# A five-hop graph network on one Trainium2 core: gates move to the first hop, the relation hop builds two weighted adjacency blocks at once, and the last hop reads its blocks from DRAM

## The chip, the core and the metric

The kernel runs on one core of one Trainium2 chip. The metric is device time of one execution in microseconds. The engines that matter here are TensorE (PE in the profile, its weight loads PEld), VectorE (DVE), ScalarE (ACT), GpSimd (POOL) and SyncE (SP); DMAs are issued from SP, ACT and POOL and move their data beside the engines.

## The reference

There are 12500 nodes with 64 features and 400000 edges, sorted by destination. Every layer normalises `x`, applies ReLU to get `h`, and adds a sum over incoming edges to `x`:

```python
h = relu(layernorm(x));  x = x + segment_sum(h[src], dst)                                      # hop 0
h = relu(layernorm(x));  x = x + segment_sum((proj[etype, src] + h_bias) * att, dst) + h @ loop_w   # hop 1
h = relu(layernorm(x));  x = x + elu(A(A(h)) @ W.T + b)      # hops 2 and 3: A sums dinv * w * dinv over edges and self loops, w = edge_weight
h = relu(layernorm(x));  pa = sigmoid(edge_attr_64 @ ps_w.T)
x = x + segment_sum(pa * (h * cj)[src], dst) * ci            # hop 4
```

`proj` holds `h @ weight[r]` for 8 relations. `pa` is called the gate here: one number for each edge, made from that edge's 64 attributes.

## The kernel before

Each of the five hops is a sum over edges, done in two ways at once. The **gathered part** takes edges in groups of 640 (five times 128). For one group POOL issues five indirect DMAs (`gathers`, L551), each fetching 128 rows of the node table; DVE makes five one-hot matrices `pick` (L1108, or L1105 with the edge weight in them); PE multiplies and accumulates them (`sum_group`, L817 and a carry from the previous group, L821); ACT copies the 64-node window out (L649) and stores it (L653). The store of a group waits until the store of the group before has landed, since windows overlap. Five slots (`U`) let POOL run up to five groups ahead; DVE writes the indices for group n+5 (L1112) after group n has landed.

The **dense part** covers the nodes from the first up to a split. There the adjacency matrix is made explicitly, as blocks of 64 destination nodes by all 12544 sources. For every two nodes DVE makes one one-hot matrix of 128 columns (source row, L1133) and one of 196 columns (source column and destination, with the edge weight multiplied in, L1134). PE multiplies the two (L850); a quad is two such products, four nodes, 392 columns. ACT copies each quad into `wide` (L663). There are 16 quads to a block, at most eight ahead of PE (`RING`), and two PSUM banks (`build`).

What each hop does:

- Hop 0: 340 gathered groups; 102 blocks are built with weight one in bf16 (L1129, L1130), multiplied at once with the features in `hs` (L827) and never stored.
- Hop 1 (relations): all 625 groups are gathered, each row scaled by ACT (`scale`, L643). Beside it 128 blocks with `edge_weight` are built and stored to `a_dram` by SP (L474), 3.1 MB a block, for hops 2 and 3. Every fifth group, DVE also makes gates: a product of 128 x 1600 attributes with `ps_w` (L1050) and a row sum (L1053); ACT applies the sigmoid (L627), loads the next attributes (L628) and stores the gates twice (L631, L632).
- Hops 2 and 3 (stream): 240 groups are gathered; 64 blocks of 128 nodes are read back from `a_dram` by SP in seven tiles each (L382) and multiplied (L827).
- Hop 4: 390 groups are gathered; 78 blocks weighted with the gates are built in f32 and multiplied at once, as in hop 0. The gates' records are brought into block order at the start of hop 3.

Between hops DVE, ACT and PE normalise and project the features; that takes longest between hops 0 and 1, where `proj` is made (L790) and stored. `PHASES` lists, for each hop, how many times a loop runs, its groups and its blocks. Order on every engine is the order of the code; nothing is rescheduled.

## Time and profile before

| | us |
|---|---|
| median of 3 runs (12902.04 to 12911.27) | 12907.07 |
| profiled execution, its own time | 12927.25 |
| its span, first to last instruction | 12925.6 |
| hop 0, from 580 | 1928.00 |
| hop 0 to hop 1 | 350.00 |
| hop 1 | 4225.00 |
| hop 2, hop 3, each | 1508.00 |
| hop 4 | 2478.00 |

Stretches are cut at round times near the first and last gather of a hop; the first one leaves out setup and the first 40 or so groups of hop 0. Busy time of an engine counts a moment once, however many instructions overlap in it; the duration of one instruction includes its latency, so the distance from one start to the next is what an instruction costs in a dense row.

### The profile page before, as it was taken

Reading aid. Unit: us, or ns where it says so; the run is one execution under the profiler, and the core shown is the slowest. Engines: PE = TensorE matmul, PEld = TensorE weight load, DVE = VectorE, ACT = ScalarE, POOL = GpSimd, SP = SyncE. Lnnn points to the kernel's source line nnn. Section 1 sums busy time; section 2 is a strip of 40 time slices with the busy share of each in tenths; the row PEclk is TensorE's granted clock in tenths of the full one; section 3 lists DMA queues with packets and bytes.
Section 4 is the critical chain, followed back from the end, with each engine's and each line's share of the span. In section 5 each row is a group of like instructions: output and inputs, shape, how many; then the busy total and the mean of one; then the engine's idle time right before and its main releaser. Section 6 shows DMA issues by size and latency. Waiting matters only on the chain.

```text
span 12925.6 us, 332948 instructions
## 1 busy us (share of the span) xinstructions
PE 9330.7 (72%) x100358; PEld 7590.6 (59%) x100358; DVE 7898.6 (61%) x33887; ACT 3646.1 (28%) x10782; POOL 9136.9 (71%) x9275
## 2 busy tenths in 40 slices
PE   0788888786666666666665677767777678888887
PEld 0566666555555555555554566656667556666665
DVE  4677777658777777777776322222222377777776
ACT  0343444314444444444443000000000022222222
POOL 1677777527777777777776677767777467777776
PEclk9899999858888888888887888888888789999999
DMA  6211111235454545445455889889888511111112
GB/s 168 55 35 35 35 35 35 49 119 159 146 153 143 154 148 148 150 146 154 144 152 165 303 305 308 306 272 318 309 307 303 183 36 31 31 31 31 31 31 46
DMA packets 1141678, 1845.96 MB, mean 143 GB/s; under 512 B 514329, under 2 KB 726422, under 8 KB 1104454
## 3 DMA queue, kind: packets, MB, share of 16 engines
q1 hardware_dynamic: 427962, 1350.65, 28.9%
q0 software_dynamic: 297312, 309.50, 12.6%
q10 hardware_dynamic: 415136, 170.98, 5.3%
q8 instruction: 543, 8.90, 0.3%
q14 instruction: 725, 5.94, 0.1%
HBM read 1324.27 MB, written 542.05 MB: 144 GB/s over the span
## 4 chain that ended last, share of the span: by engine, by line
POOL 54%; issue 20%; PE 10%; DMA 7%; ACTq 3%; DVE 3%; ACT 2%; POOLq 1%; SPq 1%; DVEq 0%
POOL rows L551 54%; DMA rows<-table,idx_now 4%; PE bank L850 3%; PE bank L817 2%; DMA agg<-summed 2%; PE bank L790 1%; PE bank L827 1%; ACT rows L643 1%; PE bank L821 1%; ACTq L653 1%; DMA wide<-agg 1%; ACTq L650 1%; ACT wide L663 1%; ACTq L692 0%; PE bank L780 0%
## 5 line engine op out<-in xcount | busy, mean ns | idle before, releaser
L551 POOL DMA_INDIRECT rows<-table,idx_now x9175 | 9053.1, 987 | 3462.1 <-issue 3367.7
L850 PE MATMUL bank<-hot 128*128 128x196 f32 (+1 forms) x16448 | 3775.0, 358 | 1513.3 <-ACT wide L663 1295.5
L850 PEld LDWEIGHTS bank<-hot 128*128 128x128 f32 (+1 forms) x16448 | 2610.0, 190 | 1982.8 <-DVE hot L1134 1146.6
L827 PE MATMUL bank<-wide,hs 128*64 128x64 f32 (+1 forms) x60368 | 3495.2, 263 | 311.2 <-issue 120.9
L827 PEld LDWEIGHTS bank<-wide,hs 128*64 128x64 f32 x60368 | 2972.8, 148 | 802.0 <-issue 586.8
L663 ACT COPY wide<-bank 128x392 f32<-128x392 f32 x4928 | 2297.9, 484 | 2867.1 <-PE bank L850 2638.3
L1112 DVE COPY idx_now<-idx_all 128x5 int32 (+1 forms) x1835 | 344.8, 188 | 4021.3 <-DMA rows<-table,idx_now 4017.2
L1134 DVE TENSOR_SCALAR hot<-iota_row,rec 128x196 f32<-128x196 f32 x6592 | 2616.0, 397 | 0.0
L817 PE MATMUL bank<-rows,pick 128*64 128x64 f32 (+1 forms) x18350 | 1599.9, 241 | 1163.8 <-DMA rows<-table,idx_now 1159.2
L817 PEld LDWEIGHTS bank<-rows,pick 128*64 128x64 f32 x18350 | 1365.4, 152 | 1574.3 <-issue 1274.0
L1133 DVE TENSOR_SCALAR hot<-iota_row,rec 128x128 f32<-128x128 f32 x6592 | 1880.7, 285 | 44.8 <-issue 21.3
L649 ACT COPY summed<-bank 64x64 f32<-64x64 f32 (+1 forms) x1835 | 379.9, 207 | 3577.4 <-PE bank L821 3462.8
L643 ACT ACTIVATE rows<-rows,weight 128x64 f32<-128x64 f32 x3125 | 814.4, 336 | 1254.3 <-issue 660.4
L1105 DVE TENSOR_SCALAR pick<-iota_row,off,weight 128x64 f32<-128x64 f32 x4350 | 1088.4, 334 | 3.2 <-issue 1.7
L1129 DVE TENSOR_SCALAR hot<-iota_h,rec 128x128 bf16<-128x128 bf16 x3264 | 900.5, 280 | 57.1 <-issue 53.3
L1130 DVE TENSOR_SCALAR hot<-iota_h,rec 128x196 bf16<-128x196 bf16 x3264 | 933.4, 291 | 2.4 <-issue 0.2
L1108 DVE TENSOR_SCALAR pick<-iota_row,off 128x64 f32<-128x64 f32 x4825 | 886.8, 274 | 0.0
L821 PE MATMUL bank<-summed,carry 64*64 64x64 f32 (+1 forms) x3670 | 650.6, 262 | 0.0
L821 PEld LDWEIGHTS bank<-summed,carry 64*64 64x64 f32 x3670 | 379.4, 145 | 141.6
L1098 DVE TENSOR_SCALAR carry<-iota_col,carry_at 64x1 f32<-64x1 f32 x1835 | 365.7, 199 | 138.9 <-issue 75.6
L1050 DVE TENSOR_TENSOR attr<-attr,ps_b 128x1600 f32<-128x1600 f32 x125 | 228.0, 1824 | 165.2 <-issue 165.2
L1053 DVE TENSOR_REDUCE z<-attr 128x25 f32<-128x1600 f32 x125 | 227.7, 1821 | 4.3
(144 smaller groups left out, 1667.4 us busy)
## 6 DMA issues: line engine op xcount, KB each, us to landing
wide<-a_dram SPq DMA_DIRECT2D x896, 896.0 KB
a_dram<-wide SPq DMA_DIRECT2D x128, 1792.0 KB
a_dram<-wide SPq DMA_DIRECT2D x128, 1344.0 KB
rows<-table,idx_now POOLq DMA_INDIRECT x9175
attr<-in_edge_attr ACTq DMA_DIRECT2D x126, 800.0 KB
table<-wide SPq DMA_DIRECT2D x49, 512.0 KB, 3.2
agg<-summed ACTq DMA_DIRECT2D x1210, 16.0 KB
table<-hs SPq DMA_DIRECT2D x4, 3136.0 KB, 8.8
```

Source lines behind the costliest of these rows:

```text
L551: pool.indirect_dma_start(out=rows[:, slot, k, 0:D], out_offset=None, in_=table[h], in_offset=bass.IndirectOffsetOnAxis(ap=idx_now[:, slot ...
L643: last = nc.scalar.mul(row, row, weight[:, bass.ds(i * (g * K) + (n * K + k), 1)])
L663: nc.scalar.copy(a_blk[n % 2][:, :, 4 * j:4 * j + 4], build[j % 2][:, 0:4 * NC].rearrange("p (n c) -> p c n", n=4)).then_inc(a_there, 1)
L817: nc.tensor.matmul(acc[s % 2][0:WIN, 0:W], pick[:, n % 2, k, :], rows[:, slot, k, 0:W], start=(k == 0), stop=False)
L821: nc.tensor.matmul(acc[s % 2][0:WIN, 0:W], carry[:, slot, :], summed[:, (slot - 1) % U, 0:W], start=False, stop=True).then_inc(group_done, 1)
L827: return nc.tensor.matmul(d_acc[b][half, 0:cols], hs[:, c, :], block_c, start=(c < 2), stop=(c >= NC - 2))
L850: last = nc.tensor.matmul(build[j % 2][:, t * KEYS:(t + 1) * KEYS], hot_of[:, j % RING, t, 0:P], hot_of[:, j % RING, t, P:P + KEYS], start ...
L1105: last = nc.vector.tensor_scalar(pick[:, n % 2, k, :], iota_row[:, 0:WIN], off[:, col], weight[:, col], ALU.is_equal, ALU.mult)
L1129: nc.vector.tensor_scalar(to[:, 0:P], iota_h[:, 0:P], field(1), None, ALU.is_equal)
L1130: last = nc.vector.tensor_scalar(to[:, P:P + KEYS], iota_h[:, :], field(0), None, ALU.is_equal)
L1133: nc.vector.tensor_scalar(to[:, 0:P], iota_row[:, 0:P], field(1), None, ALU.is_equal)
L1134: last = nc.vector.tensor_scalar(to[:, P:P + KEYS], iota_row[:, :], field(0), field(3 if h == 4 else 2), ALU.is_equal, ALU.mult)
```

## The change

Gates are made in hop 0. The host lays out the attributes so that one step is 4096 edges in a 128 x 2048 tile; `gate_logits` on PE multiplies it in four products (32 output rows, 512 columns) with `ps2`, at the head of each of the 102 blocks; ACT applies one sigmoid to 128 x 512 in mid block; SP loads and stores (`gate_part`). After hop 0 SP copies the gates into overlapping rows, ACT lays them out by group with five DMAs, and the gates' records for all 128 blocks (before, 78) are built ahead of hop 1.

In hop 1, blocks are halved to 32 nodes (256 of them) and hold both weights: for every two nodes DVE makes one one-hot matrix of 128 columns and two of 196 columns, one for each weight, and PE multiplies once with 392 columns (`pair`). Four PSUM banks take the place of two, and SP stores both kinds (four DMAs for each half block).

Hop 4 becomes a stream hop like 2 and 3, with the split at 80 and 240 groups. Tiles of the stream are now read as four half blocks where there were two blocks.

```diff
-SPLIT = [64, None, 80, 80, 50]
-PHASES = [[(17, 20, 6)], [(1, 15, 6), (60, 10, 2), (1, 10, 2)], [(7, 30, 8), (1, 30, 8)], [(7, 30, 8), (1, 30, 8)], [(39, 10, 2)]]
-FLY = (0, 4)
-STREAM = (2, 3)
+SPLIT = [64, None, 80, 80, 80]
+PHASES = [[(17, 20, 6)], [(1, 15, 12), (60, 10, 4), (1, 10, 4)]] + 3 * [[(7, 30, 8), (1, 30, 8)]]
+STREAM = (2, 3, 4)
...
-        build = bank[2:4]
+        build = bank[2:6]
...
                 sp.dma_start(tile[t].rearrange("p b c n -> p b (c n)"),
-                             a_dram[q][bass.ds(i * (2 * k) + 2 * b, 2), :, at:at + LOS, :]
+                             a_dram[h == 4][q][bass.ds(i * (4 * k) + 4 * b, 4), :, at:at + LOS, :]
...
+            def gate_part(i, k, n):
+
+                sp.wait_ge(logits, i * k + (n + 1))
+                sp.dma_start(attr[:, :, :].rearrange("p q e -> p (q e)"),
+                             edge_attr[bass.ds(i * k + (n + 1), 1), :, :].rearrange("a p e -> (a p) e")).then_inc(attr_in, 16)
+                sp.wait_ge(gate_ready, i * k + (n + 2))
+                to = gate_nat.rearrange("(s q r e) -> s q r e", q=4, r=2, e=512)
+                for q in range(4):
+                    sp.dma_start(to[bass.ds(i * k + n, 1), q, :, :].rearrange("a r e -> (a r) e"),
+                                 gate_sb[32 * q:32 * q + 2, :]).then_inc(gate_stored, 16)
...
+                                        sp.wait_ge(a_there, i * (QUADS * k) + (done + PRE_THERE))
+                                        for w in range(KINDS):
+                                            for q, part in enumerate(PARTS):
+                                                sp.dma_start(a_dram[w][q][bass.ds(i * k + (k0 + b), 1), :, :, :]
...
+                    sp.wait_ge(gate_stored, 64 * (GSTEPS + 1))
+                    sp.wait_ge(attr_in, 16 * (GSTEPS + 1))
+                    sp.dma_start(by_start_gate, overlapping(gate_nat)).then_inc(gate_copied, 16)
...
+                nc.scalar.activation(gate_sb[:, :], bank[7][:, :], ACT.Sigmoid).then_inc(gate_ready, 1)
...
+            def keep_pair(i, k, n, j):
+
+                if j == 0:
+                    act.wait_ge(a_stored[n % 2], i * (32 * k) + 64 * (n // 2 + 1))
+                act.wait_ge(built, i * (QUADS * k) + (BUILT_BEFORE[1] + QUADS * n + j + 1 + PRE_BUILT))
+                nc.scalar.copy(a_half[:, n % 2, :, :, 2 * j:2 * j + 2].rearrange("p w c t -> p w t c"),
+                               build[j % 4][:, 0:4 * NC].rearrange("p (w t c) -> p w t c", w=KINDS, t=2)).then_inc(a_there, 1)
...
                 if h == 0:
+                    act.wait_ge(gate_stored, 64 * (GSTEPS + 1))
+                    for u in range(5):
+                        part = slice(u * G // 5 * GE, (u + 1) * G // 5 * GE)
+                        act.dma_start(gate_d[:, u * G // 5 * K:(u + 1) * G // 5 * K].rearrange("p (g k) -> p g k", k=K),
+                                      gate_nat[part].rearrange("(g p k) -> p g k", p=P, k=K)).then_inc(gate_laid, 16)
...
+            def gate_logits(i, k, n):
+
+                pe.wait_ge(attr_in, i * (16 * k) + 16 * (n + 1))
+                pe.wait_ge(gate_ready, i * k + (n + 1))
+                for q in range(4):
+                    last = nc.tensor.matmul(bank[7][32 * q:32 * q + 32, :], ps2[:, :], attr[:, q, :], start=True, stop=True)
+                last.then_inc(logits, 1)
+
+            def pair(i, k, n, j):
+
+                at = BUILT_BEFORE[1] + QUADS * n + j
+                pe.wait_ge(hot_ready, i * (QUADS * k) + (at + 1))
+                pe.wait_ge(a_there, i * (QUADS * k) + (at - 3 + PRE_THERE))
+                nc.tensor.matmul(build[j % 4][:, 0:2 * KEYS], hot_f[:, j % RING, 0:P], hot_f[:, j % RING, P:P + 2 * KEYS],
+                                 start=True, stop=True).then_inc(built, 1)
...
-                nc.vector.tensor_tensor(features, features, ps, ALU.mult).then_inc(prod_ready, 1)
-                dve.wait_ge(prod_ready, i * per + (n + 1))
-                dve.wait_ge(gate_ready, i * per + (n + 1))
-                nc.vector.tensor_reduce(z25[:, :], features, AX, ALU.add).then_inc(attr_used, 1)
...
+                nc.vector.tensor_scalar(to[:, 0:P], iota_row[:, 0:P], field(1), None, ALU.is_equal)
+                nc.vector.tensor_scalar(to[:, P:P + KEYS], iota_row[:, :], field(0), field(2), ALU.is_equal, ALU.mult)
+                nc.vector.tensor_scalar(to[:, P + KEYS:P + 2 * KEYS], iota_row[:, :], field(0), field(3), ALU.is_equal, ALU.mult
+                                        ).then_inc(hot_ready, 1)
```

On DVE, at the start of hop 1, these instructions stood in a row before (`attr` holds attributes, `hot` the one-hot matrices, `rec` the records of a block):

```order
L1050 TENSOR_TENSOR attr<-attr,ps_b 128x1600
L1053 TENSOR_REDUCE z<-attr 128x25
L1133 TENSOR_SCALAR hot<-iota_row,rec 128x128
L1134 TENSOR_SCALAR hot<-iota_row,rec 128x196
L1133 TENSOR_SCALAR hot<-iota_row,rec 128x128
L1134 TENSOR_SCALAR hot<-iota_row,rec 128x196
```

And after the change, at the same place on DVE:

```order
L1181 TENSOR_SCALAR hot<-iota_row,rec 128x128
L1182 TENSOR_SCALAR hot<-iota_row,rec 128x196
L1183 TENSOR_SCALAR hot<-iota_row,rec 128x196
L1181 TENSOR_SCALAR hot<-iota_row,rec 128x128
L1182 TENSOR_SCALAR hot<-iota_row,rec 128x196
L1183 TENSOR_SCALAR hot<-iota_row,rec 128x196
```

The two gate instructions are gone, and every two nodes take three instructions where they took two.

On PE, in the first 15 groups of hop 1, two neighbouring groups read like this before (`x12` and `x14` are six and seven quads, two products each):

```order
L850 MATMUL bank<-hot 128x196 x12
L817 MATMUL bank<-rows,pick 64x65 x5
L821 MATMUL bank<-summed,carry 64x65
L850 MATMUL bank<-hot 128x196 x14
L817 MATMUL bank<-rows,pick 64x65 x5
L821 MATMUL bank<-summed,carry 64x65
```

After the change, two neighbouring groups on PE at the same place read:

```order
L875 MATMUL bank<-hot 128x392 x13
L844 MATMUL bank<-rows,pick 64x65 x5
L848 MATMUL bank<-summed,carry 64x65
L875 MATMUL bank<-hot 128x392 x12
L844 MATMUL bank<-rows,pick 64x65 x5
L848 MATMUL bank<-summed,carry 64x65
```

The rows of products between two group sums keep their place, and each product is twice as wide. In the main loop of hop 1, which has 600 of the 625 groups, there are half as many between two sums, before and after alike: 6.4 on average.

## Rows read from the trace of the kernel before

**Rows 1.** Stretches: start:end, length; PE, PEld, DVE, ACT, POOL busy; clock, DMA share, GB/s.
```profile
580.00:2508.00 1928.00, 1639.55 (x24846) 1215.26 (x24846) 1402.11 (x8029) 778.95 (x1965) 1455.64 (x1531) 0.91 0.19 35
2508.00:2858.00 350.00, 270.64 (x609) 141.60 (x610) 166.45 (x393) 36.34 (x91) 30.09 (x30) 0.52 0.36 101
2858.00:7083.00 4225.00, 2746.01 (x15575) 2249.48 (x15573) 3220.95 (x13305) 1818.79 (x5886) 3261.80 (x3096) 0.83 0.50 150
7152.00:8660.00 1508.00, 1122.02 (x15552) 1033.14 (x15552) 373.43 (x1674) 79.94 (x368) 1139.50 (x1206) 0.88 0.89 305
10401.00:12879.00 2478.00, 2138.63 (x25116) 1706.12 (x25114) 1897.63 (x7722) 706.95 (x1794) 1877.29 (x1950) 1.00 0.17 31
```

**Rows 2.** Gathers on POOL in hops 1, 2 and 4: count, busy, mean ns, idle before.
```profile
L551 POOL DMA_INDIRECT rows<-table,idx_now x3096 | 3262.3, 1054 | 946.5 <-issue 911.3 <-PE bank L821 29.5 <-DVE idx_now L1112 5.8
L551 POOL DMA_INDIRECT rows<-table,idx_now x1200 | 1134.0, 945 | 452.6 <-issue 445.0 <-DVE idx_now L1112 6.4 <-PE bank L821 1.2
L551 POOL DMA_INDIRECT rows<-table,idx_now x1950 | 1877.3, 963 | 791.9 <-issue 791.9
```

**Rows 3.** DVE in hop 1 in order of time: start, duration, instruction.
```profile
5031.70 0.20 DVE L1098 TENSOR_SCALAR carry<-iota_col,carry_at 64x1 f32<-64x1 f32 x1
...
5032.70 0.15 DVE L1112 COPY idx_now<-idx_all 128x5 int32 x1
5032.77 0.27 DVE L1133 TENSOR_SCALAR hot<-iota_row,rec 128x128 f32<-128x128 f32 x1
5032.97 0.37 DVE L1134 TENSOR_SCALAR hot<-iota_row,rec 128x196 f32<-128x196 f32 x1
5033.26 0.29 DVE L1133 TENSOR_SCALAR hot<-iota_row,rec 128x128 f32<-128x128 f32 x1
```

**Rows 4.** Two gathers beside the gate products, hop 1, in order of time.
```profile
5004.61 1.82 DVE L1050 TENSOR_TENSOR attr<-attr,ps_b 128x1600 f32<-128x1600 f32 x1
...
5005.64 1.62 POOL L551 DMA_INDIRECT rows<-table,idx_now  x1 [0.30 <-issue]
...
5006.47 1.82 DVE L1053 TENSOR_REDUCE z<-attr 128x25 f32<-128x1600 f32 x1
...
5007.56 0.94 POOL L551 DMA_INDIRECT rows<-table,idx_now  x1 [0.30 <-issue]
```

**Rows 5.** PE in hop 1 in order of time; eight instructions make four products.
```profile
5026.97 2.42 PE L850 MATMUL bank<-hot 128*128 128x196 f32 x8
...
5031.28 0.80 PE L817 MATMUL bank<-rows,pick 128*64 128x65 f32 x10
...
5032.01 0.33 PE L821 MATMUL bank<-summed,carry 64*64 64x65 f32 x2
...
5032.26 1.59 PE L850 MATMUL bank<-hot 128*128 128x196 f32 x8
```

**Rows 6.** ACT's copies of two quads in hop 1, in order of time.
```profile
5035.21 0.84 ACT L663 COPY wide<-bank 128x392 f32<-128x392 f32 x2
```

**Rows 7.** SP's DMA queue in hop 2: packets, MB, share of 16 engines.
```profile
q1 hardware_dynamic: 121856, 411.07, 76.2%
```

**Rows 8.** The same queue between hops 0 and 1, where table rows are stored.
```profile
q1 hardware_dynamic: 51934, 33.60, 33.0%
```

**Rows 9.** Pieces of the chain that ended last: start, length, what.
```profile
3092.52 7.65 DMA agg<-summed
...
7073.33 9.27 DMA a_dram<-wide
```

**Rows 10.** Between hops 0 and 1: ACT's first normalising step, and a product for `proj`.
```profile
2547.17 5.43 ACT L607 ACTIVATE wide<-hs 128x6272 f32<-128x6272 f32 x1 [41.52 <-DVE hs L946]
...
2569.34 2.06 PE L790 MATMUL bank<-w_all,hot 64*128 64x512 f32 x2 [0.16 <-DVE hot L1060]
```

**Rows 11.** Issue on ACT's DMA queue, 640 pieces of 20 bytes each: min/median/max ns.
```profile
L632 ACTq DMA_DIRECT2D gate_nat<-gate x125: 378/378/851, 2840.3 to 7053.2; - x125
```

**Rows 12.** Issue on ACT's DMA queue in setup, 17600 rows of 512 bytes: start, duration.
```profile
113.36 29.32 ACTq L692 DMA_DIRECT2D by_start<-row_nat  x1
```

More of the change, by code:

```diff
@@ L444, in _ @@
                     fast = sp.value_load(flag[0:1, 0:1], min_val=0, max_val=1)
-                if h == 3:
-                    for j in range(CHG // 4):
+                if h == 1:
+                    for j in range(CH // 4):
                         sp.wait_ge(gate_back, j + 1)
@@ new lines, in pair, with quad @@
+            def pair(i, k, n, j):
[4 more added lines that the diff above has]
+                                 start=True, stop=True).then_inc(built, 1)
+            def quad(i, k, n, j):
+                at = QUADS * n + j
+                if j == 0:
+                    pe.wait_ge(a_there, i * (QUADS * k) + (at + PRE_THERE))
+                if j < QUADS - 1:
+                    for c in share(j, QUADS - 1, NC):
+                        last = product(c, n % 2, a_blk[(n + 1) % 2][:, c, :], BN)
+                if j == QUADS - 2:
+                    last.then_inc(applied, 1)
@@ L880, in _ @@
                     fast = pe.value_load(flag[0:1, 0:1], min_val=0, max_val=1)
-                if h == 3:
-                    pe.wait_ge(gate_in, 16 * CHG)
-                    for j in range(CHG // 4):
+                if h == 1:
+                    pe.wait_ge(gate_in, 16 * CH)
+                    for j in range(CH // 4):
                         if j >= 2:
```

263 lines of the change are left out of this document (128 added, 135 removed).

## The prediction

> **What bounds the kernel now.** I read the stretches first, then the gathers on POOL, then the order in time inside hop 1. The stretches [rows 1] show every hop near one pace. Each group needs five gathers on POOL, so the count of gathers over five is the number of groups in a stretch: hop 0 has 306 groups in 1928 us, 6.30 us each; hop 1 619 in 4225, 6.82; hop 2 (hop 3 is its twin) 240 in 1508, 6.28; hop 4 390 in 2478, 6.35. A gather takes 0.945 us in hop 2 and POOL then waits 0.30 for nothing that the profile shows [rows 2, 4], so five cost 6.22 us. That is the floor of every hop: POOL's idle time is "issue" almost alone, and waits for PE or DVE are about 35 us of 4225 in hop 1. A group dropped is worth about 6.3 us; a DVE or PE instruction dropped is worth nothing unless it stood in POOL's way. In hop 1 it did: a gather takes 1.054 us there, 0.963 in hop 4 [rows 2], which is 0.45 us a group.
>
> **Hop 4.** It goes from 390 groups to 240 and becomes the twin of hop 2, whose 1508 us [rows 1] is the price: the same blocks, tiles and weighted picks. Gone are 78 blocks of building, with PE busy for 2139 of 2478 us; none of that set the pace. 2478 to 1508 is **-970 us**.
>
> **Hop 1.** All 625 groups stay. DVE loses 125 products and row sums, 2 x 1.82 us each [rows 4], 455 us together, and gains a 196-column one-hot for every two nodes. One group's picks, from L1098 to the next hot instruction, cost 1.07 us; two nodes cost 0.49 us from start to start, the wide one 0.29 of it [rows 3]. The stretch says what that is under way: busy 3221 us less 451 for products is 4.47 us a group; less 1.07 it is 3.40 for 3.28 quads (2048 over 625), 0.52 for two nodes. With the third instruction at 0.30 that is 0.82. The main loop has 6.4 such in a group: 6.4 x 0.82 + 1.07 = 6.32 us, just above POOL's 6.22. The first 15 groups carry 12.8 each: 11.6 us, 174 us together, where DVE alone sets the pace.
>
> PE: the product doubles its columns. Eight instructions, four products, took 1.59 us where the clock was high [rows 5], 0.40 a product; doubled at most 0.80, so 6.4 x 0.80 + 0.98 (from L817 to the next product) = 6.1 us, and nearer 5.6 if weight loading hides better behind twice the columns. ACT: copies double in count, 6.4 x 0.42 [rows 6] = 2.7 us, beside the group's scaling, window copy and store; ACT was busy 1819 of 4225 [rows 1]. So four engines stand between 5 and 6.4 us, and POOL still ends last if DVE stays out of its way. How far it does is the uncertain price. With five gathers at 1.354 a group POOL took 6.77. The gather beside L1050 took 1.62 where the next one, beside L1053, took 0.94 [rows 4]: about 0.14 us a group that goes. What is left over the floor is 0.41, next to 3.40 us of one-hot work; with 5.25 us of it, 0.63: 6.85. From below, hop 4 pays 1.263 a gather beside the same instructions, 6.32. I take 6.8, near the row of the same hop. 610 x 6.8 + 174 = 4322, against 625 x 6.82 = 4263 now: **+59 us**. The range is 6.32 to 7.7 (rivals).
>
> The Trainium skill (SBUF — State Buffer, "Who interferes with whom") says that a VectorE operation on two SBUF tensors takes only the read interface shared with GpSimd, while building DMA descriptors needs the write side, so L1050 should not hold a gather up. By that rule the 0.14 would not return, and hop 1 would be 85 us longer than I say; the 1.62 beside 0.94 speaks against it, and I go by the rows.
>
> SP stores both kinds: a half block brings the same bytes as a block did, in four DMAs, twice as often. The last such store took 9.27 us [rows 9]; a half block lasts 16 x 6.8 / 6.4 = 17 us, so the buffer two half blocks back is free in time. ACT's wait for it costs nothing unless stores stretch beyond 17. Behind ACT's wait would stand its copies, so PE.
>
> **Hop 0.** PE gains four 512-column products at the head of each of 102 blocks. The nearest row is L790, 2.06 us for one such product [rows 10] in a stretch with clock share 0.52 [rows 1]; at 2.4 GHz half, 4.1 us for four, and less if their separate output rows overlap. PE is idle for 288 us of the stretch, 3.1 us for each of its 92 blocks. So the cost is between 0 and (4.1 - 3.1) x 102 = 100 us; I take **+20**, since POOL keeps the pace as long as PE fits, and a busier PE (clock 0.91 here, 1.00 in hop 4 with as much to do [rows 1]) may well clock higher. ACT's sigmoid and SP's five DMAs a block lie in idle time (ACT busy 779 of 1928); SP's record loads queue behind the gates' wait, with a block in hand.
>
> **Between hops 0 and 1.** ACT now issues 80000 pieces of 20 bytes before it normalises. It was idle 41.5 us there [rows 10]. By L632's 640 pieces in 0.378 us [rows 11] that is 47 us; by L692's 17600 rows in 29.3 [rows 12], 133. So +6 to +92; I take +30. The gates' records (32 gathers on POOL, idle then) lie beside the projection, but transposing and storing them comes after it, ahead of the first one-hots: +10, with POOL's five groups as cover. Sum **+40**.
>
> **Stream hops.** Tiles come in pieces of half the length, 1792 bytes for 3584. SP's queue took 0.762 x 16 x 1508 / 121856 = 0.151 us for a mean 3373 bytes [rows 7] and 0.0356 for 647 [rows 8]: about 8 ns fixed and 0.042 ns a byte, so two halves cost 5% more than a whole. The DMA share rises from 0.89 to 0.93: **0**, at most 60 us a hop. Removing the gates' record work from the start of hop 3 gives nothing that I can see.
>
> **The sum.** -970 + 59 + 20 + 40 = -851. The profiled execution took 12927 us (span 12925.6), 20 above the median; on the median's scale 12907 - 851 = 12056, say **12055**.
>
> **Rivals.** *Hop 1 gains.* With products gone POOL falls to hop 4's pace: 610 x 6.32 + 174 = 4029, 293 less than forecast, so 11760. For it: same instructions, same POOL, 0.963 a gather. Against: hop 4 has half the one-hots. Chance 0.17.
>
> *POOL is held off in hop 1.* If every gather loses what one wide one-hot occupies, 0.29 us, a group takes 5 x 1.535 = 7.68: 610 x 7.68 + 174 = 4859, so 12590. For it: gathers stretch in the hop with one-hots; against: hop 4's 0.963. Chance 0.09. The Trainium skill (SBUF — State Buffer, "Who interferes with whom") has such a rule: a two-port VectorE instruction holds the shared pair to its end and GpSimd waits in full. By that rule this rival is the likely case; hop 4's gathers beside the same one-hots agree with it little.
>
> *The chain of window stores.* A store of a group waits for the one before, and takes 7.65 us when it meets a burst of block stores [rows 9]; with its issue and copy some 8.4. Bursts of 9.3 us in 17 would hold 55% of groups: 0.55 x 8.4 + 0.45 x 6.5 = 7.6, 4810 us, so 12540. Against: ACT has slack to catch up between bursts. Chance 0.06.
>
> *Tiles bind the stream.* If a 1792-byte piece costs 0.1 us, not 0.084, a hop's tiles take 229376 x 0.1 / 16 = 1434, with the other queues 1627: three times +119, so 12410. Chance 0.05.
>
> *Slower than before.* PE stays at 1.2 GHz in hop 1. Four products took 2.42 us there [rows 5]; a wide one is two of those, 1.21, so a group is 6.4 x 1.21 + 1.96 = 9.7 us, and the first 15 take 17.4: 6179 us, so 13910. It turns slower from 8.2 us a group: 4263 + 910 - 174, over 610. For it: the share is 0.83 in hop 1 now. Against: the busier stretches have the higher shares [rows 1], and an engine that is late is never idle. Chance 0.04.
>
> **How the numbers follow.** The forecast has 0.59, with its own range 11850 to 12300 (hop 1 at 6.5 to 7.1, hop 0 and the gap at their bounds). With the gain below and most of the two 7.6 cases above, 11740 to 12600 leaves out under 0.2. Differences under 0.2% (26 us) can't be told from none. Only the last rival is slower: 0.04; within 0.2%, 0.01; faster, 0.95.
>
> **What would show it.** Hop 4 at about 1508 us with 1200 gathers; a stray from that falls on the tiles. Hop 1 near 4320, with gathers at 1.06 and DVE busy over 90%; at 0.96 the first rival, above 1.2 the second; waits on the window store the third; PE waiting for nothing at a share near 0.5 the last. Hop 0's PE idle should shrink to about 1 us a block and its length stay. I would be most wrong if four engines at 6 us each cannot run beside each other with eight one-hots and four banks between them.

## The result, and the profile after

The changed kernel takes **12541.6 us** (median of 4 runs, 12531.0 to 12544.2), the kernel before 12909.2 in the same session: a ratio of **0.9714**, 95% interval 0.9702 to 0.9726. It is 368 us faster. The forecast was 12055 us and a gain of about 850: the sign and the range hold, the size does not. The profiled execution took 12544.2 us (span 12542.4), so all terms below are against a difference of spans of 12925.6 - 12542.4 = 383 us.

The stretches of the kernel after, in the columns of [rows 1]: hop 0, the gap to hop 1, hop 1, hop 2 and hop 4.

```profile
580.00:2522.00 1942.00, 1684.04 (x25576) 1192.38 (x25572) 1401.33 (x8019) 856.20 (x2085) 1471.16 (x1530) 0.94 0.29 85
2522.00:3130.00 608.00, 252.25 (x522) 124.39 (x522) 130.86 (x254) 26.16 (x60) 32.75 (x35) 0.50 0.97 75
3130.00:7676.00 4546.00, 3659.07 (x15692) 1930.27 (x15692) 4018.60 (x17288) 3676.73 (x7846) 3531.99 (x3123) 0.99 0.58 209
7745.00:9251.00 1506.00, 1126.27 (x15552) 1035.02 (x15552) 369.67 (x1674) 79.15 (x368) 1133.49 (x1200) 0.88 0.92 305
10990.00:12495.00 1505.00, 1136.32 (x15552) 1049.68 (x15552) 372.71 (x1674) 79.95 (x368) 1133.27 (x1200) 0.87 0.92 305
```

Hop 4 is now the twin of hop 2, as forecast. Two rows are out of line: the gap, where no compute engine is half busy and DMA is at 0.97, and hop 1, where DVE, ACT and PE are all above 80%. Stretches cut at round times hide some tens of us, so the sum is made from the gathers' starts, from the first to the last of a hop:

| part | before, us | after, us | difference | forecast |
|---|---|---|---|---|
| hop 0, 1700 gathers | 2132.8 | 2150.9 | +18 | +20 |
| last gather of hop 0 to first of hop 1 | 317.7 | 610.5 | **+293** | +40 |
| hop 1, 3125 gathers | 4246.0 | 4529.2 | **+283** | +59 |
| hops 2 and 3 | 2997.0 | 2996.2 | -1 | 0 |
| hop 4 | 2470.4 | 1497.8 | **-973** | -970 |
| start, other gaps, tail | | | -4 | 0 |

Against the forecast sum of -851 there are 468 us missing: 253 in the gap and 224 in hop 1, while the other parts came out 9 us better.

**The gap.** The longest pieces of the chain that ended last between 2500 and 3140 us (start, length, what), and the DMA queues of the stretch (packets, MB, share of 16 engines):

```profile
2522.77 106.54 ACTq L773
2629.34 85.00 ACTq L773
2714.37 60.63 ACTq L773
2775.03 63.99 ACTq L773
2839.07 5.44 ACT wide L635
```

```profile
q10 hardware_dynamic: 80160, 1.62, 50.6%
q1 hardware_dynamic: 73656, 41.70, 41.3%
```

L773 is ACT's five copies of the gates into the edge layout. ACT's next instruction, the Square of the normalising step (L635), starts at 2839, 316 us after the chain reached them. The 80000 pieces moved only 1.6 MB, but took 0.506 x 16 x 608 / 80160 = 0.061 us of a DMA engine each. Issue went at the pace of those engines: while the last of the five was being issued, for 64 us in which no other queue moved data, 16064 pieces of this queue were done, one transfer's worth (64 x 16 / 16064 = 0.064 us each).

**Hop 1.** The costliest groups of the stretch (count, busy us, mean ns, idle before), as [rows 2] for the gathers:

```profile
L579 POOL DMA_INDIRECT rows<-table,idx_now x3123 | 3532.7, 1131 | 995.3 <-issue 880.5 <-PE bank L848 85.2 <-DVE idx_now L1153 29.6
L875 PE MATMUL bank<-hot 128*128 128x392 f32 x8192 | 3074.2, 514 | 879.0 <-ACT wide L679 723.5 <-DVE hot L1183 155.3
L679 ACT COPY wide<-bank 128x392 f32<-128x392 f32 x4096 | 2882.8, 871 | 9.5 <-PE bank L875 9.2
```

Two suspects. POOL's gathers take 1.131 us, not the 1.054 of [rows 2], and POOL waits for next to nothing else: 3125 x (1.131 + 0.305) = 4488 of 4529 us. But ACT's copy of a bank takes 0.871 us, on as many elements as the copies of [rows 6], and PE waits 723 us for it; the chain gives both nearly the same share:

```profile
by line: POOL rows L579 24.3%; ACT wide L679 20.2%; issue 17.1%; DMA rows<-table,idx_now 9.5%; PE bank L875 4.4%; ACT rows L662 4.4%; ACTq L669 3.6%; ACTq L672 3.1%; DVE hot L1182 2.3%; DVE hot L1183 2.2%; DVE hot L1181 1.9%; PE bank L844 1
```

### The profile page after: what moved, and what is told of

It is laid out like the page before. It is cut to its first block, busy times and chain, and to the rows that moved or that the text cites. A ratio compares the mean times of both kernels' runs of the same rounds, so it can differ in the third digit from the quotient of the medians.

```text
span 12542.4 us, 313216 instructions
## 1 busy us (share of the span) xinstructions
PE 9263.1 (74%) x91622; PEld 6560.9 (52%) x91622; DVE 7132.8 (57%) x31691; ACT 4949.8 (39%) x11416; POOL 8663.9 (69%) x8537
## 4 chain that ended last, share of the span: by engine, by line
POOL 45%; issue 18%; ACT 9%; PE 7%; DMA 7%; ACTq 6%; DVE 5%; SPq 1%; POOLq 1%; DVEq 0%
POOL rows L579 44%; ACT wide L679 7%; DMA rows<-table,idx_now 6%; ACTq L773 3%; PE bank L875 2%; ACT rows L662 2%; PE bank L817 1%; ACTq L669 1%; PE bank L854 1%; ACTq L672 1%; PE bank L844 1%; DVE hot L1182 1%; DVE hot L1183 1%; DVE hot L1181 1%; DMA wide<-agg 1%
## 5 line engine op out<-in xcount | busy, mean ns | idle before, releaser
L579 POOL DMA_INDIRECT rows<-table,idx_now x8425 | 8568.8, 1017 | 3372.6 <-issue 3185.3
L854 PE MATMUL bank<-wide,hs 128*64 128x128 f32 (+1 forms) x57624 | 3597.2, 279 | 325.9 <-DMA wide<-a_dram 216.1
L875 PE MATMUL bank<-hot 128*128 128x392 f32 x8192 | 3074.2, 514 | 879.0 <-ACT wide L679 723.5
L854 PEld LDWEIGHTS bank<-wide,hs 128*64 128x64 f32 x57624 | 3168.5, 150 | 711.1 <-issue 410.8
L679 ACT COPY wide<-bank 128x392 f32<-128x392 f32 x4096 | 2882.8, 871 | 9.5 <-PE bank L875 9.2
L875 PEld LDWEIGHTS bank<-hot 128*128 128x128 f32 x8192 | 1389.0, 191 | 2202.1 <-DVE hot L1183 1236.8
L844 PE MATMUL bank<-rows,pick 128*64 128x64 f32 (+1 forms) x16850 | 1396.9, 233 | 1136.2 <-DMA rows<-table,idx_now 1134.4
L1183 DVE TENSOR_SCALAR hot<-iota_row,rec 128x196 f32<-128x196 f32 x4096 | 1579.6, 386 | 0.0
L1182 DVE TENSOR_SCALAR hot<-iota_row,rec 128x196 f32<-128x196 f32 x4096 | 1546.3, 378 | 0.0
L1181 DVE TENSOR_SCALAR hot<-iota_row,rec 128x128 f32<-128x128 f32 x4096 | 1194.6, 292 | 287.4 <-PE bank L875 147.5
L687 ACT COPY wide<-bank 128x392 f32<-128x392 f32 x1632 | 771.5, 488 | 821.1 <-PE bank L891 805.1
L891 PE MATMUL bank<-hot 128*128 128x196 bf16 x3264 | 565.2, 261 | 24.6 <-ACT wide L687 14.2
```

The source lines that it names most:

```text
L579: pool.indirect_dma_start(out=rows[:, slot, k, 0:D], out_offset=None, in_=table[h], in_offset=bass.IndirectOffsetOnAxis(ap=idx_now[:, slot ...
L679: nc.scalar.copy(a_half[:, n % 2, :, :, 2 * j:2 * j + 2].rearrange("p w c t -> p w t c"), build[j % 4][:, 0:4 * NC].rearrange("p (w t c) - ...
L844: nc.tensor.matmul(acc[s % 2][0:WIN, 0:W], pick[:, n % 2, k, :], rows[:, slot, k, 0:W], start=(k == 0), stop=False)
L854: return nc.tensor.matmul(d_acc[b][half, 0:cols], hs[:, c, :], block_c, start=(c < 2), stop=(c >= NC - 2))
L875: nc.tensor.matmul(build[j % 4][:, 0:2 * KEYS], hot_f[:, j % RING, 0:P], hot_f[:, j % RING, P:P + 2 * KEYS], start=True, stop=True).then_i ...
L1181: nc.vector.tensor_scalar(to[:, 0:P], iota_row[:, 0:P], field(1), None, ALU.is_equal)
```

## The experiments

"Hop 1" below is the time from its first gather to its last; "late" is the part of it in which a gather starts over 0.5 us after the one before has ended, worked out from the starts. Runs without an interval are one profiled execution.

**Without the layout.** The five copies on ACT's queue go, and SP loads `att` where it loaded `gate_d`.

```diff
-                    for u in range(5):
...
-                        act.dma_start(gate_d[:, u * G // 5 * K:(u + 1) * G // 5 * K].rearrange("p (g k) -> p g k", k=K),
-                                      gate_nat[part].rearrange("(g p k) -> p g k", p=P, k=K)).then_inc(gate_laid, 16)
```

> The five copies of the gates into the edge layout (ACT's queue, line 773) are left out, so the last hop weighs its picks with the attention weights and not with the gates; nothing else is touched. Theory 'blocked queue': these five copies of 80000 pieces of 20 bytes each hold ACT's queue for 316 us and layernorm's Square stands behind them, so the gap from hop 0 to hop 1 falls from 608 us to 300-350 us, the time by 260-310 us to 12230-12290, hops 1 to 4 unchanged. Rival 'gate records': the gap is long because the gates' records are copied, gathered, turned and stored before hop 1; then the gap stays above 500 us and the time falls by less than 100 us.

12251 us. The gap (the stretch between the two gathers, columns as above):

```profile
2519.00:2835.00 316.00, 251.93 (x522) 124.26 (x522) 131.09 (x254) 26.19 (x60) 36.96 (x36) 0.51 0.50 139
```

It is 318 us, what it was before the change (317.7), although the gates' records are still copied, gathered, turned and stored in it. All of the +293 is the layout, and the records are free.

**The copy's order.**

```diff
-                nc.scalar.copy(a_half[:, n % 2, :, :, 2 * j:2 * j + 2].rearrange("p w c t -> p w t c"),
-                               build[j % 4][:, 0:4 * NC].rearrange("p (w t c) -> p w t c", w=KINDS, t=2)).then_inc(a_there, 1)
+                nc.scalar.copy(a_half[:, n % 2, :, :, 2 * j:2 * j + 2],
+                               build[j % 4][:, 0:4 * NC].rearrange("p (w t c) -> p w c t", w=KINDS, t=2)).then_inc(a_there, 1)
```

> Only the order in which ACT's copy out of the banks (line 679) walks its 392 elements is changed: node pair innermost (runs of two elements written, the bank read with a stride) where it was column innermost (single elements written 128 bytes apart). Theory 'ACT paces hop 1': the copy falls from 0.87 us to about the 0.48 us that the copy before took, ACT needs about 5 us per group where it needs about 7, hop 1 falls from 4546 us to 4250-4350 (6.8-6.95 us per group) and the time by 200-300 us to 12240-12340. Rival 'POOL beside DVE': the copy gets shorter all the same, but the gathers stay at 1.13 us with 0.28 us between them, hop 1 stays at 4480-4550 and the time within 60 us of 12541. Rival 'the bank's stride is as dear': the copy stays at 0.8 us or more and nothing moves.

12501.7 us (0.9673 of before, 0.9657 to 0.9689), 40 less than the kernel after. Groups of hop 1:

```profile
L579 POOL DMA_INDIRECT rows<-table,idx_now x3122 | 3480.2, 1115 | 997.2 <-issue 902.1 <-PE bank L848 62.8 <-DVE idx_now L1153 32.3
L679 ACT COPY wide<-bank 128x392 f32<-128x392 f32 x4096 | 1777.6, 496 | 220.8 <-PE bank L875 204.1
```

ACT loses 1105 us of busy time, and hop 1 falls by 49, to 4480. The suspect that took a fifth of the chain was nearly worthless: the gathers stayed at 1.115.

**Another layout.** After hop 3 the gates come in groups of 640 (2560-byte runs), PE turns them, ACT copies seven banks into `weight`; L773 is gone.

```diff
+                    sp.dma_start(gate_in_order, gate_nat[0:E].rearrange("(u g x) -> g u x", u=5, x=GE)
+                                 ).then_inc(gate_laid, 16)
...
+                            last = nc.tensor.transpose(bank[2 + n % 4][:, q * (G // 5):(q + 1) * (G // 5)],
+                                                       gate_in_order[:, u, k::K], ident[0:G // 5, 0:G // 5])
...
+                        nc.scalar.copy(to, back.rearrange("p (q g) -> p q g", g=G // 5)).then_inc(edge_in, 1)
```

> The gates are laid out in another way and place: after hop 3 one transfer brings them in groups of 640 (2560-byte runs) into the free half of the wide buffer, PE turns them in 25 transposes and ACT copies seven banks into the weights; ACT's five copies after hop 0 are gone. Theory 'blocked queue': the first gap falls as without the layout (to 300-350 us), the gap from hop 3 to hop 4 stays within 25 us of its 190 us, the time falls by 240-310 us to 12230-12300. Rival 'a new wait in the last gap': the load, the turns and the copies stand ahead of ACT's fills, and the last gap grows by 50 us or more.

12241 us. The first gap is 318 us, and the last one 201.5 where it was 197.3 in the kernel after: the new work costs some 4 us there.

**Both together.**

> The copy's order and the turned layout together. If ACT's queue is the cause at both places the gains add: 12541 less 240-310 less 200-300 gives 11930-12100, near the 12055 that was forecast. If POOL beside DVE sets hop 1, only the layout's gain comes: 12230-12300.

12214.8 us (0.945, 0.9434 to 0.9466). Hop 1 takes 4477:

```profile
L582 POOL DMA_INDIRECT rows<-table,idx_now x3122 | 3478.5, 1114 | 996.5 <-issue 900.7 <-PE bank L857 65.3 <-DVE idx_now L1170 30.5
```

Only the layout's gain came, with some 25 us of the copy's. From here on hop 1 is the question, and this version the base. Its gathers show where they are stretched: 379 that met no one-hot in their first 0.945 us took 0.951 us on average, and 1941 that lay wholly beside a row of one-hots took 1.169 (a row is one in which DVE stands idle for less than 0.06 us between two of them).

**The third one-hot left out.**

```diff
-                nc.vector.tensor_scalar(to[:, P + KEYS:P + 2 * KEYS], iota_row[:, :], field(0), field(3), ALU.is_equal, ALU.mult
-                                        ).then_inc(hot_ready, 1)
```

> On the version with the new copy order and the turned layout (first to last gather of hop 1: 4477 us, a gather 1.114 us with 0.305 us to the next): the third one-hot of every pair is not made, so the second kind of block, and with it hops 2 to 4, reads old numbers; a memset of the ring of one-hots at the start is added. All theories on POOL give hop 1 as 3125 times (the gather's mean and 0.305 us). Theory 'DVE time': the gathers stretch with the time that DVE spends in the one-hots; two of three operations are left, 0.67 us of 1.06, so the gather falls to 1.03-1.06 us, what it was before the change (1.054), hop 1 to 4180-4280 us and the time by 200-300 us to 11910-12010. Rival 'store traffic': the blocks are still copied and stored, so the gathers stay at 1.09-1.12 us and the time within 60 us of 12215.

12037 us. The gather falls below the expectation, to 0.986, but hop 1 only to 4292, since 151 gathers are late by 301 us together. Groups of hop 1:

```profile
L583 POOL DMA_INDIRECT rows<-table,idx_now x3121 | 3078.4, 986 | 1209.7 <-issue 893.1 <-PE bank L858 202.6 <-DVE idx_now L1171 114.1
L1199 DVE TENSOR_SCALAR hot<-iota_row,rec 128x128 f32<-128x128 f32 x4095 | 1286.8, 314 | 1328.6 <-PE bank L885 1024.0 <-issue 175.4 <-DMA rec<-records 19.4
```

So the third one-hot stretches a gather by 0.128 us, 3125 x 0.128 = 400 us of POOL. DVE now stands idle for 1329 us ahead of its pairs, 1024 of them waiting for PE, whose products have the largest share of the chain (24.8%).

**The kernel before, without the products.** DVE's two instructions for the gates are replaced by a copy of 25 columns.

```diff
-                nc.vector.tensor_tensor(features, features, ps, ALU.mult).then_inc(prod_ready, 1)
-                dve.wait_ge(prod_ready, i * per + (n + 1))
                 dve.wait_ge(gate_ready, i * per + (n + 1))
-                nc.vector.tensor_reduce(z25[:, :], features, AX, ALU.add).then_inc(attr_used, 1)
+                nc.vector.tensor_copy(z25[:, :], features[:, :, 0]).then_inc(attr_used, 1)
```

> The kernel before, without the products and row sums for the gates on DVE (lines 1050 and 1053; a copy of 25 columns is in their place, so the gates are not the reference's, and all else, the loads of the edge features too, stays). The prediction's step: of the gathers' 1.054 us in hop 1, 0.14 us a group belongs to the products, so the gather falls to 1.02-1.03 us, hop 1 by 70-110 us and the time to 12800-12840. Rival by the rule on interfaces: the products do not hold a gather, the time stays within 30 us of 12907. Rival 'most of it': two 4-byte one-hots alone cost what they cost in the version without the third, 0.986 us a gather; then hop 1 falls by 180-230 us and the time to 12680-12730.

12841 us, at the edge of the first theory's range, but by the rival's gather. The gathers of hop 1, the first one-hot of a pair, and the chain by line:

```profile
L551 POOL DMA_INDIRECT rows<-table,idx_now x3121 | 3047.8, 977 | 1111.0 <-issue 877.8 <-PE bank L821 215.1 <-DVE idx_now L1110 18.1
...
L1131 DVE TENSOR_SCALAR hot<-iota_row,rec 128x128 f32<-128x128 f32 x4089 | 1192.6, 292 | 23.7 <-PE bank L850 21.4
```

```profile
by line: DMA agg<-summed 22.9%; PE bank L850 16.3%; PE bank L817 10.9%; issue 10.8%; ACT rows L643 5.5%; ACTq L653 4.7%; DVE hot L1132 4.2%; PE bank L821 3.9%; ACTq L650 3.9%; ACT wide L663 3.4%; DVE hot L1131 2.6%; DVE pick L1106 2.0%; ACT
```

The products took 1.053 - 0.977 = 0.076 us a gather, 0.38 us a group and not 0.14. Of the 238 us that POOL gets back, hop 1 gives only 83, because the chain moves to the landing of the window stores (`agg<-summed`): 113 gathers are late, by 194 us. The last line of the first view matters further on: the pairs of this version, of two one-hots, follow one another almost without a pause (24 us of idle time ahead of all of them), and 1140 gathers wholly beside rows of them took 0.999 us, where three one-hots gave 1.169.

**One comparison each.** The weighted one-hots lose their weights.

```diff
-                nc.vector.tensor_scalar(to[:, P:P + KEYS], iota_row[:, :], field(0), field(2), ALU.is_equal, ALU.mult)
+                nc.vector.tensor_scalar(to[:, P:P + KEYS], iota_row[:, :], field(0), None, ALU.is_equal)
```

> On the same version: the two weighted one-hots are made unweighted, one comparison with one scalar per partition where there were a comparison and a product with two; as many instructions on as many elements. Weights are left out of the blocks, so the sums of hops 2 to 4 are not the reference's. Theory 'DVE time': the operations last as long (0.38 us), the gathers stay at 1.09-1.13 us, the time within 50 us of 12215. Rival 'two operations in one': what stretches a gather is the form with two operations and two scalars, since hop 0, where DVE is as busy with comparisons alone, gathers in 0.96 us; then the gather falls to 0.95-0.98 us, hop 1 to 3930-4020 us and the time by 450-550 us to 11670-11770.

12420 us: both theories miss. The operations got shorter (0.316 us), DVE less busy (3509 us of 4707), and the gathers longer, 1.199; 156 of them took over 3 us. One of these in order of time:

```profile
5013.82 0.27 DVE L1198 TENSOR_SCALAR hot<-iota_row,rec 128x128 f32<-128x128 f32 x1
...
5013.94 4.73 POOL L582 DMA_INDIRECT rows<-table,idx_now  x1 [0.30 <-issue]
...
5017.55 0.31 DVE L1200 TENSOR_SCALAR hot<-iota_row,rec 128x196 f32<-128x196 f32 x1
...
5017.78 0.20 DVE L1156 TENSOR_SCALAR carry<-iota_col,carry_at 64x1 f32<-64x1 f32 x1
...
5018.98 0.94 POOL L582 DMA_INDIRECT rows<-table,idx_now  x1 [0.31 <-issue]
```

The gather began with a run of one-hots and ended at 5018.67, which is 0.89 us after the run's last one-hot gave way to the group's picks (5017.78): it looks as if it stood still for the whole run and then took its ordinary time. In the kernel after, one gather in ten takes over 1.5 us. What holds a gather here is not DVE's busy share, which is lower than in the base. A run of one-hots alone does not do it either: of the 1216 gathers wholly beside such a run in this version, 85% took under 1.1 us. The moment at which they begin tells them apart. Of the gathers with nothing but one-hots beside their first 0.9 us, 131 began 0.12 to 0.18 us after the start of a 128-column one-hot, like the one above, and took 3.45 us on average; 443 began 0.06 to 0.12 us after the 196-column one that follows and took 1.05. In the base the same two moments give 1.57 (101 gathers) and 1.01 (319). This is read off the traces; no run moved the start of a gather, and why the moments differ is not shown.

**All with two operations.** The first one-hot gets a product with 1.0.

```diff
-                nc.vector.tensor_scalar(to[:, 0:P], iota_row[:, 0:P], field(1), None, ALU.is_equal)
+                nc.vector.tensor_scalar(to[:, 0:P], iota_row[:, 0:P], field(1), ones[:, 0:1], ALU.is_equal, ALU.mult)
```

> On the version with the new copy order and the turned layout (12215 us, gathers of hop 1 1.114 us): the first one-hot of a pair, the only one with a single comparison, gets a product with 1.0 per partition behind its comparison, so that all three are of the two-operation form; values stay. Theory 'form': it is the single comparison in 4 bytes that holds a gather off (three of them gave 1.199 us); without any the gathers take 0.95-0.98 us, hop 1 4000-4200 us and the time falls to 11740-11940. Theory 'share of streaming': every 4-byte one-hot holds POOL while its elements stream, and the second scalar only adds time in which nothing streams; from start to start the three take 0.195 + 0.291 + 0.291 us now and 0.26 + 0.29 + 0.29 then, the share of streaming falls by a twelfth and the gather to 1.07-1.11 us, the time to 12080-12200. Rival 'DVE time': DVE works longer, the gathers take 1.12-1.20 us and the time is 12230-12450.

12589 us:

```profile
L582 POOL DMA_INDIRECT rows<-table,idx_now x3121 | 3893.1, 1247 | 977.1 <-issue 913.0 <-PE bank L857 42.4 <-DVE idx_now L1170 21.6
```

The form with one operation is not the cause. "DVE time" named the direction, not the size; and time alone doesn't order the three versions either: 0.66, 0.78 and 0.84 us a pair from start to start go with gathers of 1.199, 1.114 and 1.247.

**16 bits.** `iota_row` becomes `iota_h` in the three instructions, and `hot_f` a 16-bit view.

```diff
-        hot_f = hot[:, 0:RING * (P + 2 * KEYS)].rearrange("p (q n) -> p q n", q=RING)
+        hot_f = hot[:, 0:RING * (P + 2 * KEYS) // 2].bitcast(bf16).rearrange("p (q n) -> p q n", q=RING)
```

> On the same version: the one-hots of hop 1 are written in 16 bits (the weights in the blocks are rounded to 8 bits of mantissa), as hop 0's are, from the 16-bit row of numbers; two operations in one are kept. Theory 'width': 4-byte one-hots are what stretches the gathers; written in 16 bits the gathers go as in hop 0, 0.95-0.98 us, hop 1 falls to 3930-4020 us and the time to 11670-11770. Rival 'DVE time': the operations get as short as hop 0's (0.28-0.29 us), 0.87 us of 1.06 is left, and the gather falls to 1.06-1.09 us, the time by 80-170 us to 12045-12135. Rival 'two operations in one': the gathers stay at 1.09-1.12 us and the time within 60 us of 12215. PE's product, shorter in 16 bits, is worth nothing in each of the three, since POOL waits for PE 78 us in hop 1 in all.

**11947.5 us** (0.9253, 0.9238 to 0.9269). The gathers and the window's scaling in hop 1:

```profile
L582 POOL DMA_INDIRECT rows<-table,idx_now x3121 | 2998.6, 961 | 1205.8 <-issue 938.8 <-PE bank L857 254.3 <-DVE idx_now L1170 12.8
...
L665 ACT ACTIVATE rows<-rows,weight 128x64 f32<-128x64 f32 x3117 | 812.2, 336 | 1217.9 <-issue 633.4 <-DMA agg<-summed 573.2 <-DMA records<-wide 11.3
```

The gathers do what "width" expects, the time does not: hop 1 takes 4208, because 267 gathers are late by 326 us. Behind POOL stood the window stores again; ACT waits 573 us for their landings.

**Wide again, from 16 bits.** Base as before, only the three `iota_row` are `iota_h`.

> On the version with the new copy order and the turned layout (12215 us, gathers of hop 1 1.114 us): the one-hots of hop 1 are made from the 16-bit row of numbers but written in 4 bytes. Theory 'written width': the gathers stay at 1.09-1.13 us and the time within 60 us of 12215. Theory 'read width': the gathers go as with 16-bit one-hots, 0.95-0.98 us, and the time is within 80 us of 11947, PE's longer product left aside.

12212 us: what is read does not matter.

```profile
L582 POOL DMA_INDIRECT rows<-table,idx_now x3121 | 3488.4, 1118 | 995.8 <-issue 906.6 <-PE bank L857 61.5 <-DVE idx_now L1170 27.7
```

**16 bits, twice.** Every 16-bit one-hot is made a second time into a ring that nobody reads.

> On the version with 16-bit one-hots (11947 us, gathers of hop 1 0.961 us, DVE busy 3447 of 4213 us): every one-hot is made twice, first into a second ring that nobody reads, so that DVE sets the pace of hop 1 and works nearly without pause. Theory 'written width': operations that write 16 bits leave a gather alone however long they follow one another; the gathers stay at 0.95-0.99 us, and hop 1 goes at DVE's pace, 6.4 x 2 x 0.65 + 1.0 = 9.3 us a group, 5700-6000 us. Theory 'no pause': a gather waits for a pause of DVE whatever is written, and with 16 bits there was one in time; then the gathers rise to 1.2 us or more, as with three 4-byte one-hots of the two-operation form (1.247 us).

13767 us; hop 1 takes 6017 at DVE's pace. The gathers:

```profile
L583 POOL DMA_INDIRECT rows<-table,idx_now x3121 | 3459.0, 1108 | 2554.0 <-PE bank L858 1761.5 <-issue 792.4
```

1.108 us, between the theories. With DVE at 5944 of 6027 us, 16-bit one-hots stretch gathers too, on average less than 4-byte ones do. In the 16-bit version before it, 1523 gathers wholly beside rows of one-hots took 0.964 us, so pauses of DVE are not all that helped there; how much came of the width, of the pauses and of the moments at which gathers begin stays open.

**Half of the stores.** The second kind's blocks are not stored.

```diff
-                                        for w in range(KINDS):
+                                        for w in range(1):
```

> On the same version: the second kind of block is built and copied but not stored (half of hop 1's writes to DRAM), and the last hop streams the first kind's blocks, so it weighs by the edge weights. Theory 'store traffic': transfers stretch the gathers; half of the added bytes gone gives a gather of 1.03-1.06 us and the time by 150-250 us to 11965-12065. Theory 'DVE time' and the two on DVE's forms: the gathers stay at 1.10-1.12 us; only the twelve or so gathers that wait for a late group come earlier, and the time stays within 60 us of 12215.

12102 us, hop 1 4385, between the two again:

```profile
L582 POOL DMA_INDIRECT rows<-table,idx_now x3121 | 3390.7, 1086 | 991.0 <-issue 895.3 <-DVE idx_now L1170 48.1 <-PE bank L857 47.6
```

The stores that the change added cost 0.028 us a gather, 92 us of hop 1. By what way was not settled.

**Spread stores.** SP stores a half block's second kind half a half block later (on the 16-bit version).

```diff
+                                        if k0 + b > 0:
+                                            sp.wait_ge(a_there, i * (QUADS * k) + (done - QUADS // 2 + PRE_THERE))
+                                            store_half(i, k, k0 + b - 1, 1)
                                         sp.wait_ge(a_there, i * (QUADS * k) + (done + PRE_THERE))
-                                        for w in range(KINDS):
...
+                                        store_half(i, k, k0 + b, 0)
```

> On the version with 16-bit one-hots (11947 us; hop 1 4208 us from first to last gather, 326 us of them in 267 late gathers, and 34% of its chain in landings of window stores): SP stores the second kind of a half block not behind the first but half a half block later, so that a burst is two transfers and not four; the bytes stay. Theory 'bursts': a window store that meets a burst lands late, and the next waits for it; with bursts half as long the late gathers lose half of their 326 us or more, hop 1 takes 3960-4070 us and the time falls by 130-250 us to 11700-11820. Rival 'bytes': what slows the landings is the traffic as such; nothing moves by more than 40 us.

**11778.3 us** (0.9122, 0.9107 to 0.9137), the fastest here, 763 us below the kernel after. Hop 1 takes 4039, and 112 gathers are late by 109 us:

```profile
L588 POOL DMA_INDIRECT rows<-table,idx_now x3121 | 3002.9, 962 | 1032.2 <-issue 930.5 <-PE bank L863 83.0 <-DVE idx_now L1176 18.8
```

With the same bytes in shorter bursts two thirds of the late time are gone, so it is the bursts that held the window stores up.

**Spread stores with 4-byte one-hots.**

> The spread stores of the 11778 us version with 4-byte one-hots (that is, on the 12215 us version). If POOL's stretched gathers are what sets hop 1 there, the window stores have slack and the spread is worth nothing: gathers 1.09-1.13 us, time within 40 us of 12215. If bursts of stores are part of why gathers stretch (without half of the stores they took 1.086 us), the gathers fall to 1.07-1.10 us and the time by 50-130 us.

12156 us, gathers 1.105, hop 1 4432: some 45 us of hop 1, one execution, between the two cases.

## Why the prediction failed, by its steps

**Hop 4, the stream hops: right; hop 0 right by luck.** -973 for -970, -1 for 0, +18 for +20. 1792-byte pieces raised the DMA share to 0.92 (forecast 0.93) and left 1200 gathers at 0.945 us: POOL paces these hops, so the dearer pieces cost nothing. The rival "tiles bind the stream" is out. Hop 0's +20 was chosen between 0 and 100 for products that PE might not fit in. PE fitted them with ease: its busy time in the stretch rose by 44 us, half a microsecond a block, and its idle time, which was to shrink to about 1 us a block, is still 2.8. The 18 us are the gathers', 0.961 us each for 0.951, 1700 of them, a term that the forecast did not have there.

**The layout: wrong, the term was +6 to +92, taken at +30, and it is +293.** The step that failed took 640 pieces from [rows 11] at 0.378 us and multiplied. That row is what ACT spends to issue one transfer; it says nothing on when its pieces are done. Of five transfers of 16000 pieces the first was issued in 0.68 us and the second in 106.5: ACT stood still while the engines worked the pieces off. The upper bound, 133 us, counted pieces by [rows 12], an issue again. At the 0.061 us that a piece cost, 16 engines need 80000 x 0.061 / 16 = 305 us. The term lacked a row for the price of such a piece; the 8 ns and 0.042 ns a byte that the prediction fitted to other transfers would have made 9 ns of it. The gates' records were taken at +10 and are 0, under the projection as argued.

**Hop 1: right in its parts on PE and DVE, wrong in POOL's.** Two nodes cost DVE 0.82 us of busy time, reckoned as the prediction did, and 0.82 was forecast; the wide product takes 0.725 us a pair (at most 0.80), PE's clock was 0.99, so the slower rival is out. What the prediction held against that rival, that the busier stretches have the higher shares, is misread: in [rows 1] PE is busy for 77% of the gap at a share of 0.52 and for 65% of hop 1 at 0.83.

The step that failed scaled POOL's rest over its floor, 0.41 us a group, with the time of the one-hots, to 0.63. Measured are 5 x (1.131 - 0.945) = 0.93, and 7.20 us for a group of the main loop where 6.8 was forecast (the first 15 groups took 141 us, not 174). Two errors lay in it, of opposite sign. The products' part was taken at 0.14 us from one pair of gathers [rows 4]; without the products it is 0.38 less, so two one-hots alone leave 5 x (0.977 - 0.945) = 0.16. And the rest does not grow with time: two one-hots with all of the change's stores leave 5 x (0.986 - 0.945) = 0.21, and the third, about half as much work again, makes that 0.85 (1.114). That it closes pauses between the pairs does not explain it: with two one-hots a gather takes 0.977 us where DVE has 24 us of idle time ahead of its pairs, and 0.986 where it has 1329; with three it has 198. The rows of one-hots also grow longer, from some 3 us in the version of before without the products to some 5 in the base. Why the third costs so much more than the first two stays open; the traces show that the stretch goes with the moment at which a gather begins.

The kernel after shows it in a row of time: a gather inside a run of one-hots that is not stretched, one beside picks, and one stretched inside the next run, which began 0.12 us after a 128-column one-hot:

```profile
5356.90 0.40 DVE L1182 TENSOR_SCALAR hot<-iota_row,rec 128x196 f32<-128x196 f32 x1
...
5357.01 0.94 POOL L579 DMA_INDIRECT rows<-table,idx_now  x1 [0.30 <-issue]
...
5358.26 0.94 POOL L579 DMA_INDIRECT rows<-table,idx_now  x1 [0.30 <-issue]
...
5358.31 0.20 DVE L1139 TENSOR_SCALAR carry<-iota_col,carry_at 64x1 f32<-64x1 f32 x1
...
5359.38 0.27 DVE L1181 TENSOR_SCALAR hot<-iota_row,rec 128x128 f32<-128x128 f32 x1
...
5359.50 1.72 POOL L579 DMA_INDIRECT rows<-table,idx_now  x1 [0.31 <-issue]
```

The rival "POOL is held off" was nearer in kind, at 1.235 a gather (chance 0.09); the measured 1.131 lies between it and the forecast's 1.055. That every one-hot costs every gather its length is wrong; that some gathers are held for microseconds and others beside the same one-hots not at all is what the rows show.

The Trainium skill (SBUF — State Buffer, "Who interferes with whom") says that a VectorE instruction in a two-port mode keeps the shared pair, and that the other engine is blocked in full. The 4.73 us gather agrees in so far as it stood still; but the rule speaks of one instruction, this gather stood beside a run of them, and 85% of the gathers beside such runs were not held. The same section of the Trainium skill infers that a product of two SBUF tensors leaves the building of descriptors alone. The version of before without the products speaks against it for the pair of instructions that was removed, 1.053 to 0.977; in the kernel before, the 204 gathers that ran mainly beside the product took 1.46 us on average, the 150 that ran mainly beside the row sum 1.05.

**ACT's copies: the price was wrong and cost little.** 0.42 us a copy was forecast from [rows 6]; in the changed kernel it takes 0.685 from start to start. It writes single elements 128 bytes apart where the copy before wrote runs of four. Put right, it gave some 25 to 50 us. The Trainium skill (SBUF — State Buffer, "Door 1: The DMA port swizzle") says that SBUF wants two accesses or more to a 16-byte line. The traces agree: one to a line took 0.871 us here, two 0.496, four 0.48. The order in which the bank is read differs between these copies as well, and was not tried by itself.

**Window stores: priced at 12540, chance 0.06.** (Its 0.55 x 8.4 + 0.45 x 6.5 is 7.55, not 7.6, so it should have read 12510.) The time came out there, but by another way. In the kernel after few gathers are late (13, by 47 us). The chain comes to the front once POOL is freed: four versions have 109 to 326 us of late gathers, and in two of these the landing of window stores is the largest share of the chain.

## What to carry to other kernels

The issue time of a DMA is no price of the DMA: count the pieces, look for a row that prices a piece on the DMA engines, and ask what stands behind the transfer on the issuing engine. Where an engine's instructions stretch beside another engine's work, the stretch does not scale with busy time; here the third one-hot of a row cost three times what the first two had, and the moment at which a gather began told the stretched ones from the others. Before a gain on the pacing engine is booked, look for the chain that stands just behind it: here PE's products and the ordered window stores took back some half of what POOL gained (44 to 65% in three versions).

## What the runs showed of the hardware

- A copy from DRAM to DRAM in 20-byte pieces cost 0.061 us of a DMA engine for each piece, and its issuing queue was held for 316 us by five transfers of 16000.
- An ACT copy of 128 x 392 elements from a bank took 0.871 us when it wrote single 4-byte elements 128 bytes apart, 0.496 us in runs of two.
- A gather's 0.945 us became up to 9.75 us beside 4-byte one-hots of DVE (in the version with one comparison each); the mean is 0.977 and 0.986 with two to a pair, 1.114 with three, 1.199 with three shorter ones, 1.247 with three longer ones. With three 16-bit ones it was 0.961, and 1.108 with six. The rule behind the order of these is open.
- Gathers beside the same kind of one-hots fared by the moment of their start: 3.45 us on average for those that began 0.12 to 0.18 us after a 128-column one-hot, 1.05 for those that began 0.06 to 0.12 us after the next one (one comparison each).
- In the 16-bit version PE's clock share in hop 1 fell to 0.57 (the base had 0.97), while POOL waited 254 us for PE there, where it had waited 65 in the base; whether the clock cost time was not tried.
